# Half products between row-max tiles, and a router copy placed ahead of a square root

**Trace summary.** The page is one execution under the profiler, slowest core; times in us unless marked ns, Lnnn a source line. Parts: engine busy times, 40 slices in busy tenths (PEclk is TensorE's granted clock), DMA queues, the critical chain, the costliest instruction groups (busy, mean ns, idle before and its releaser), DMA issues. The chain is left out here.

```text
span 625.2 us, 13251 instructions
## 1 busy us (share of the span) xinstructions
PE 549.8 (88%) x4939; PEld 295.0 (47%) x4939; DVE 456.6 (73%) x827; ACT 428.0 (68%) x767; POOL 143.8 (23%) x200
## 2 busy tenths in 40 slices
PE   3994799984877999999999999999999988489994
PEld 2884599982431222222222222222223355289993
DVE  6886444445799999999999999999996037734441
ACT  2326355531644899999999999999999954556560
POOL 1000366741362000000000000000003303067752
PEclk9996599996965999999999999999999999589997
DMA  6925322212444001001010000100000000732212
GB/s 160 374 58 112 70 70 73 70 34 73 151 164 134 21 15 40 14 10 32 15 39 15 17 26 14 39 15 22 19 2 2 2 2 1 136 78 77 71 54 84
DMA packets 33237, 37.63 MB, mean 60 GB/s; under 512 B 4089, under 2 KB 27257, under 8 KB 33113
## 3 DMA queue, kind: packets, MB, share of 16 engines
q1 hardware_dynamic: 29497, 27.74, 15.5%
q0 software_dynamic: 3680, 9.07, 5.4%
HBM read 23.03 MB, written 14.57 MB: 60 GB/s over the span
## 5 line engine op out<-in xcount | busy, mean ns | idle before, releaser
L1378 DVE TENSOR_REDUCE halves<-psum 128x2 f32<-128x1024 f32 x256 | 295.8, 1217 | 11.2 <-PE psum L1459 9.4
L1409 ACT ACTIVATE probs<-psum 128x512 f32<-128x512 f32 x512 | 275.5, 596 | 24.5 <-PE psum L1444 18.6
L1505 PE MATMUL psum<-probs,vst 128*32 128x256 f32 x2048 | 164.5, 394 | 6.7 <-ACT ctxT L1419 6.7
L1459 PE MATMUL psum<-kst,qst 48*128 48x512 bf16 x512 | 106.2, 399 | 8.9 <-DVE halves L1378 8.5
L1444 PE MATMUL psum<-qst,kst 51*128 51x512 bf16 x512 | 108.3, 392 | 0.7 <-DMA qst<-shift_rows 0.7
L810 PE MATMUL psum<-f_xT,f_w_now 128*128 128x128 f32 x736 | 93.0, 281 | 1.5 <-DVE f_xT L711 0.8
L1505 PEld LDWEIGHTS psum<-probs,vst 128*32 128x32 f32 x2048 | 41.1, 108 | 108.1 <-issue 56.9
L810 PEld LDWEIGHTS psum<-f_xT,f_w_now 128*128 128x128 f32 x736 | 88.6, 197 | 2.7 <-DVE f_xT L711 1.4
L1444 PEld LDWEIGHTS psum<-qst,kst 51*128 51x128 bf16 x512 | 27.9, 93 | 103.1 <-ACT probs L1409 92.1
L751 ACT ACTIVATE f_w_now<-w_sb 128x1024 f32 x46 | 48.4, 1056 | 31.8 <-PE psum L810 17.7
L1324 POOL TENSOR_TENSOR shift_parts<-shift,once 128x16 bf16<-128x16 f32 x16 | 3.6, 228 | 272.9 <-DVE shift L1384 272.9
(11 more groups left out here) (202 smaller groups left out, 476.8 us busy)
## 6 DMA issues: line engine op xcount, KB each, us to landing
w_sb<-L_ffn_w SPq DMA_DIRECT2D x1, 4096.0 KB, 15.0
qst<-q_parts SPq DMA_DIRECT2D x60, 48.0 KB
kst<-k_parts SPq DMA_DIRECT2D x28, 96.0 KB
rows<-f_hrow SPq DMA_DIRECT2D x8, 258.0 KB, 4.9
rows<-X SPq DMA_DIRECT2D x8, 256.0 KB, 4.7
k_parts<-parts SPq DMA_DIRECT2D x4, 384.0 KB, 3.0
q_parts<-parts SPq DMA_DIRECT2D x4, 384.0 KB, 3.0
X<-L_attn_a_x SPq DMA_DIRECT2D x2, 512.0 KB, 4.8
```

The source lines that it names most:

```text
L1378: dve.tensor_reduce(halves[:, s % 2, half, qt, 2 * pair:2 * pair + 2], bank, AX_X, ALU.max, negate=True).then_inc(dve_drained, 1)
L1409: act.activation(probs[:, a % 4, j, :], bank, ACT.Exp, scale=SCALE).then_inc(act_drained, 1)
L1459: last = pe.matmul(bank[:, j, :], qst[at:at + PROWS, s, pair, qt * P:(qt + 1) * P], kst[at:at + PROWS, b, pair, half * 512:(half + 1) * 51 ...
L1505: last = pe.matmul(VALUE_BANK[32 * h:32 * (h + 1), cols], vst[:, b, a, h, :], probs[:, a % 4, h, cols], start=(a + j == 0), stop=(a + j == ...
```

**Timings so far.**

| what | value |
|---|---|
| time before, median of 3 | 623.69 us |
| the profiled execution: its time, its span | 627.0 us, 625.2 us |
| busy share of the span: PE, DVE, ACT, POOL | 88%, 73%, 68%, 23% |
| granted PE clock, 165 to 170 us | 1.00 |
| granted PE clock, 170 to 175, 175 to 180 us | 0.60, 0.50 |
| granted PE clock, 180 to 185 us | 0.84 |
| granted PE clock, 185 to 190, 190 to 195, 195 to 200, 200 to 205 us | 0.50 in each |
| granted PE clock, 205 to 210 us | 0.99 |
| DVE's shift of the first unit starts | 188.87 us |
| first score product starts | 195.96 us |
| router's last turn on PE: start, length | 526.76 us, 0.60 us |
| last operation of the last normalisation on DVE: start, length | 529.73 us, 0.17 us |

**Reference program.**

```python
def attn_b(x, ...):                                # 16 heads of 8 channels
    q, k, v = x @ Wq + bq, x @ Wk + bk, x @ Wv + bv
    attn = softmax(q @ k.T * scale)
    y = x + (attn @ v) @ Wo + bo
    return layernorm(y) * gamma + beta
def ffn(x, ...):                                   # x is layer-normed first
    route = softmax(x @ router_w + router_b)
    # silu(a) * g @ w2[e] of the best expert e, times its probability
x = x + attn_b(layernorm(x)); x = x + ffn(layernorm(x))
```

**Change tried.** Products 4, 5 and 6 leave `project`. In `attend`'s opening, products 4 to 7 and the two value quarters of batch 1 are each cut into two halves, and the twelve halves stand behind tiles 0, 1, 3, 4, 6, 7, 8, 10, 11, 12, 13 and 15. In `output`, ACT makes the router's last copy before the square root.

```diff
@@ project, PE
                         pick(*Q0)
                         pick(*Q1)
-                        for n, drained in ((4, 3), (5, 4)):
-                            pe.wait_ge(t_copied, drained)
-                            product(pe, n).then_inc(qk_done, 1)
-                        pe.wait_ge(sel_by_act, 3)
-                        product(pe, 6).then_inc(qk_done, 1)
@@ values_of
-            def values_of(pe, g, bank):
-                for k in range(4):
+            def values_of(pe, g, bank, lo=0, hi=4):
+                for k in range(lo, hi):
...
-                last.then_inc(v_done, 1)
+                if hi == 4:
+                    last.then_inc(v_done, 1)
@@ attend
-                LATE = [4, 6, 8, 10]
+                LATE = {0: (4, 0), 1: (4, 1), 3: (5, 0), 4: (5, 1), 6: (6, 0), 7: (6, 1), 8: (7, 0), 10: (7, 1),
+                        11: (8, 0), 12: (8, 1), 13: (9, 0), 15: (9, 1)}
...
-                        opening.append(("late", 0, LATE.index(n), 0))
+                        opening.append(("late", 0, *LATE[n]))
@@ attend, PE, "late"
-                                if a < 2:
-                                    pe.wait_ge(head_ready, 4)
-                                    last = product(pe, 7, a * QH // 2, (a + 1) * QH // 2)
-                                    if a == 1:
+                                if a < 8:
+                                    if a == 7:
+                                        pe.wait_ge(head_ready, 4)
+                                    else:
+                                        pe.wait_ge(t_copied, 3 + a % 2 if a < 6 else 4)
+                                    last = product(pe, a, j * QH // 2, (j + 1) * QH // 2)
+                                    if j == 1:
                                         last.then_inc(qk_done, 1)
                                 else:
-                                    pe.wait_ge(head_ready, 3 + a)
-                                    values_of(pe, a, banks[a - 2])
+                                    pe.wait_ge(head_ready, a - 3)
+                                    values_of(pe, a - 6, banks[a - 8], 2 * j, 2 * j + 2)
@@ output, ACT
                         router.on_act(act, NG - 2)
+                        router.on_act(act, NG - 1)
                         norm_sqrt(act)
-                        router.on_act(act, NG - 1)
```

**Forecast.** The prediction took DVE's reductions, about 1.15 us each, to bound the opening up to the shift. Gains of 2.9 + 1.2 = 4.1 us at most, less 0.3 us, gave 619.9 us, between 618.6 and 621.9 us.

**Effect.** Run time went down by 0.81%.

The changed kernel takes 619.99 us, the median of 6 runs (619.31 to 620.61). The kernel before, run beside it on the same chip, takes 624.63 us (623.21 to 625.55). The ratio is 0.9919, with a 95% interval of 0.9897 to 0.9942; that is 5.1 us (3.6 to 6.4). The same kernel timed again later gave 0.9926 (0.9901 to 0.9951), 4.6 us (3.1 to 6.2). The kernel is faster by 0.8%.

What follows compares the result with a forecast made beforehand.

Steps and rivals of the forecast that it cites:

- The end of the project block: End of project: without products 4, 5 and 6 it ends with ACT's last copy, first max tile 1.9 us earlier.
- The opening up to the shift: Attend's opening: halves remove DVE's one idle 0.99 us behind a whole value quarter; 2.9 us up to the shift.
- 0.3 us taken off: Opening: deduction of 0.3 us because twelve pieces in sixteen tiles leave the ring of two little slack.
- Passing on to the end: Behind the shift: the following units are a chain without slack, so the opening's 2.9 us should reach the end.
- The router: Output block: with the last copy at 527.4, PE ends at or before 529.9 us, so 1.2 us go.
- The other way out: Opening: clock falls anyway, PE bounds it (23.4 against 18.4 us), 5 us eat both gains, 624.7 us; called unlikely.

**Why the prediction was right, and where it was not.**

The main cause of the measured 4.6 us (medians; 5.1 us by the ratio, 3.6 to 6.4) is the opening of the softmax attention (the row-max tiles of the first 512 queries, up to the shift), 3.46 us in the traces: 1.95 us because the block ahead of it no longer waits for three products on the matmul engine, and 1.51 us because that engine's granted clock stays at full speed through the opening. The router's earlier copy adds 1.02 us. The three make 4.48 us.

- **The end of the project block: right.** It was predicted that without products 4, 5 and 6 the block would end with ACT's last copy, 1.9 us sooner. The first row-max product came 0.31 us behind that copy in place of 2.26 us, which is 1.95 us, and it was 0.3 us in all four traces with the three products moved and 2.3 us in all others.

- **The opening up to the shift: the mechanism missed, the size too small.** The prediction held that DVE's one idle stretch of 0.99 us came from a whole value quarter, and that halves would remove it. Halves without the move left an idle 0.47 us and shortened the opening by 0.26 us; the kernel took 1.001 times the time before (0.9992 to 1.0028). With the products moved but everything left whole, the opening was 19.49 us against 20.75, so the halves are worth at most 0.25 us. What counts is the clock. Before, it fell to half (1.2 GHz) at 171 us, 3.3 us into an opening in which PE had only two products of 0.39 us per tile to do at first; from then on a whole value quarter took 2.08 us, DVE waited 0.99 us for it, and shorter waits made up the rest. With the products moved into the first tiles it stayed at 2.4 GHz to 182.5 us, 0.9 us past the end of the last piece; a half product took 0.70 us, and the 17 reductions ran in 19.24 us with no gap. What shows it is the kernel before with filler of 128 rows between its tiles and nothing moved or cut: the clock held to 191 us, a whole value quarter took 1.16 us, and 16 reductions ran without a gap in 18.19 us, as in the kernel with the pieces moved whole. Its opening took 19.96 us, 0.62 us of it a wait that the filler itself makes. That is read from its trace alone: the time of that kernel was 0.9999 of before (0.9972 to 1.0026), which holds both no gain and 1.5 us. The prediction had the clock only as a condition for the halves; it was the cause itself, and the opening's part came to 1.5 us, not 1.0. The Trainium skill's page "TensorE: Matmul & The Clock Gate", section "What's actually happening", says the same of the direction: "the default state is throttled, and activity releases the throttle." This case's rows agree for the filler of 128 rows, with 1.00 granted where the kernel before had 0.50 in the same stretch. But more work was not enough by itself: with each 48-row product of the tiles issued twice, the clock fell as in the kernel before, and the opening took 21.49 us.

- **0.3 us taken off: not needed.** The prediction feared that twelve pieces in sixteen tiles would leave the ring of two banks between PE and DVE too little slack. At the full clock a tile's pair (0.39 us) and a half product (0.70 us) fit beside a reduction, and DVE never waited.

- **Passing on to the end: right in the main, with noise that was left out.** It was predicted that what the opening gains would reach the end. The stretch from the first score product to the output block was 311.72 us before and 311.53 us after. But it varied between 310.9 and 312.9 us over nine traces. The two longest, 312.8 and 312.9 us, are those in which the half clock lasted 12 us behind the first score product; in the others it lasted 8.2 to 9.1 us, and why they still differ by 1.3 us is open. The trace with the opening changed alone is one of the two, and lost 1.1 us there; that kernel gained only 2.2 us (1.1 to 3.4), where the traces' opening gave 3.46.

- **The router: mechanism right, 0.2 us too large.** It was predicted that with the copy ahead of the square root PE would be done before DVE, so that DVE would lose its wait for PE, 1.2 us; this leaves 0.33 us from DVE's own last operation to the next block. PE was done before DVE (523.94 against 524.73 us), but DVE went on only after 0.55 us, where it had been 1.57, so the gain is 1.02 us. It also depends on the clock: in two kernels with the old order PE's last eight products ran at full speed, in 1.06 us and not 1.8, and the stretch was 3.95 us, so against them the 3.70 us with the copy ahead are 0.25 us less. Alone the copy gained 1.2 us (0 to 2.5).

- **The other way out did not come.** A clock that falls all the same would have made PE the limit, for 624.7 us (the prediction's own terms add up to 624.6). The clock held in both traces of the change.

- **The total.** 619.9 us was predicted and 619.99 measured. That the two meet within 0.1 us is luck: the predicted gain was 3.8 us from a base of 623.69 us, and that base was 624.63 us when measured beside the change. By the traces the three terms are 0.5 us more in the opening and 0.2 us less at the router than predicted, and the 0.3 us taken off was not lost. What remains between the three terms and 5.1 us is within the interval. It may lie in the second expert network: its first 16 products ran at the full clock, in 2.05 us, in three of three traces with the router's copy ahead and in one of six without; in the other five they took 3.2 to 3.8 us. Whether the copy does this stays open.

**What to carry to other kernels.**

Where VectorE bounds a stretch and the matmul engine idles between its pieces, read the granted clock before explaining its waits: work moved into the idle time can cost nothing and even shorten the stretch by keeping the clock up, if it stands right at the start, where the clock would otherwise fall (here pieces from the fifth tile on came after the fall). Work that ends a block behind all other engines is the first to move, if it fits elsewhere: here its whole tail of 1.95 us was gained. Compare single traces cut at common events, since the clock of stretches that nobody touched moved the spans here by 3 us.

**What the runs showed that was not expected.**

- Repeating bf16 products of 48 rows did not hold the clock (it fell 3.7 us after the first), while two idle bf16 products of 128 rows per tile, or fp32 products of 128 rows, did. The kernels differ also in how long PE was occupied per tile, so it is not shown that the rows are the reason.

- How long the half clock lasts differs between executions of the same code. The first expert network, alike in all kernels, got its full clock back at 69 us in one trace and at 78 us in another. Behind the first score product it took 8.7 and 8.8 us in the two traces of the change, and 12 us in the one with the same opening alone, in which PE was busy for 11.97 of those 12 us. The same page of the Trainium skill and section calls the number of matmuls that run at the lower clock "run-variable"; the traces agree in that the length differs from one execution to the next. Its price at the start of the second expert network, first 16 products of the kernel before, then of the kernel after:

```profile
549.22 3.19 PE L810 MATMUL psum<-f_xT,f_w_now 128*128 128x128 f32 x16 [0.38 <-DVE f_xT L727]
```

```profile
542.93 2.05 PE L810 MATMUL psum<-f_xT,f_w_now 128*128 128x128 f32 x16 [0.38 <-DVE f_xT L727]
```
